# A DLRM interaction tower: a longer ring of high parts, layer 0 kept together, and more low parts on GpSimd

### What is the reference?

```python
e = jnp.stack([tbl_f[ids[:, f]] for f in range(39)], axis=1)   # (512, 39, 16)
x0 = xk = e
for idx, (W, b) in enumerate(params):          # W: (39, k, 128), k = 39, 64, 64
    z = relu(einsum('bhd,bkd,hks->bsd', x0, xk, W) + b[None, :, None])
    if idx != 2:
        xk = z[:, :64, :]
        direct.append(z[:, 64:, :])
    else:
        direct.append(z)
logit = sum(concatenate(direct, axis=1), axis=-1)
h = relu(concatenate([logit, dense_ctx], 1) @ W_top1 + b_top1)
h = relu(h @ W_top2 + b_top2)
y = h @ W_top3
```

### What does the change do?

Of the 16 low parts of a block GpSimd makes 12 in place of 8 and VectorE 4 in place of 8. The ring of highs has 3 slots in place of 2, and the slots of both rings are counted from 0 in every layer. VectorE makes its lows one group behind the products in place of two. All four groups of layer 0 stand at the end of layer 1. The sum over direct01 stands ahead of the first product of layer 2 in place of behind it. The transposes are at groups 2, 4, 7 and 9 in place of 4, 6, 8 and 10, and their copies go through a buffer of half the size in two stages, of which the second waits until the first is written to DRAM; the first stage is written between the loads of layer 2. The parts of the diff that only rename the search for the last user of a slot, and those on the first blocks, are cut.

```diff
@@ -38,17 +38,18 @@
 
 
 SPLIT = {0: {},
-         1: {1: "pool", 3: "dve", 5: "pool", 7: "dve", 9: "pool", 11: "dve", 13: "pool", 15: "dve"},
-         2: {1: "pool", 3: "dve", 5: "pool", 7: "dve", 18: "pool", 9: "dve", 11: "pool", 13: "dve"}}
+         1: {1: "pool", 3: "dve", 5: "pool", 7: "pool", 9: "pool", 11: "dve", 13: "pool", 15: "pool"},
+         2: {1: "pool", 3: "dve", 5: "pool", 7: "pool", 18: "dve", 9: "pool", 11: "pool", 13: "pool"}}
 P_RING, B_RING = 8, 4
-H_RING, L_RING = 2, 3
-LOW_LAG, PASS_LAG = 2, 2
-AHEAD, REST_AT = 3, 2
+H_RING, L_RING = 3, 3
+LOW_LAG, PASS_LAG = 1, 2
+AHEAD = 4
 LOW, MANY = 10, 21
 MID = 4
 
 
-TURN_AT = {4 + 2 * r: r for r in range(4)}
+TURN_AT = {2: 0, 4: 1, 7: 2, 9: 3}
+STAGE_AT = 6
 COPY_LAG = 2
 
 EVACUATE_LAG = {0: 2, 1: 2, 2: 0}
...
@@ -141,13 +142,13 @@
 
     def half(b):
 
-        two = layer(2, b)
-        return two[:REST_AT] + layer(0, b + 1)[AHEAD:] + two[REST_AT:] + with_next(b + 1)
+        return layer(2, b) + with_next(b + 1)
 
     def with_next(b):
 
         one, zero = layer(1, b), layer(0, b + 1)
-        return one[:-1] + zero[:1] + one[-1:] + zero[1:AHEAD]
+        assert len(zero) == AHEAD
+        return one[:-1] + zero[:1] + one[-1:] + zero[1:]
 
     def n_tiles(groups, what):
         return sum(what(g.layer, t) for g in groups for t in g.tiles)
...
@@ -159,7 +160,7 @@
 
 
 
-    prologue = apart(layer(0, 0)) + apart(layer(1, 0)) + layer(0, 1)[:AHEAD]
+    prologue = apart(layer(0, 0)) + apart(layer(1, 0)) + layer(0, 1)
     body = half(0) + half(1)
     tail = [g for g in half(0) if (g.layer, g.block) != (0, 2)] + layer(2, 1)
     HALF = len(half(0))
...
@@ -167,19 +168,17 @@
     for groups, ahead in ((prologue, len(body) - len(prologue)), (body, 0), (tail, 0)):
         for n, g in enumerate(groups):
             g.slot = 2 * (n + ahead) % P_RING
-        highs_before = lows_before = 0
-        if groups is prologue:
-            highs_before, lows_before = -n_tiles(prologue, split) % H_RING, -n_tiles(prologue, cut) % L_RING
         for g in groups:
+            if g.tiles[0] == 0:
+                highs = lows = 0
             for k, t in enumerate(g.tiles):
                 if split(g.layer, t):
-                    g.high_slot[k] = highs_before % H_RING
-                    highs_before += 1
+                    g.high_slot[k] = highs % H_RING
+                    highs += 1
                 if cut(g.layer, t):
-                    g.low_slot[k] = lows_before % L_RING
-                    lows_before += 1
+                    g.low_slot[k] = lows % L_RING
+                    lows += 1
         assert not n_tiles(groups[-max(LOW_LAG, PASS_LAG):], cut)
-    assert n_tiles(body, split) % H_RING == 0 and n_tiles(body, cut) % L_RING == 0
 
     class Run:
 
...
@@ -531,17 +535,13 @@
                     for t in tiles:
                         load_x0b(b, t)
 
-            def write_block(bt, i, rounds):
-                sp.wait_ge(s_x0t, rounds)
-                for twice in (1, 0):
-                    sp.dma_start(block_rows(bt * 2 + i)[twice * F:(twice + 1) * F, :],
-                                 x0t[:, i].rearrange("p d b -> p (d b)")).then_inc(s_dram, 16)
-
-            def write_x0(bt, rounds):
-
+            def write_stage(t, h):
+
+                sp.wait_ge(s_x0t, t * (D // 4) + 2 * h + 2)
                 for i in range(2):
-                    write_block(bt, i, rounds)
-
+                    for twice in (1, 0):
+                        sp.dma_start(block_rows(t * 2 + i)[twice * F:(twice + 1) * F, h * BANK:(h + 1) * BANK],
+                                     x0t[:, i].rearrange("p d b -> p (d b)")).then_inc(s_dram, 16)
 
             sp.wait_ge(s_wsum, 1)
             sp.wait_ge(s_dram_first, 2 * 16)
...
@@ -559,13 +559,15 @@
             def one_half(run, i, turned):
 
                 b = run.b0 + i
-                for n, g in zip(run.find(2, i), GROUPS[2]):
+                for at, (n, g) in enumerate(zip(run.find(2, i), GROUPS[2])):
                     sp.wait_ge(s_prod, run.products(n))
                     for t in g:
                         load_x0rep(b + 1, t)
+                    if turned is not None and at == STAGE_AT:
+                        write_stage(turned, 0)
                 if turned is not None:
-                    write_x0(turned, (turned + 1) * (D // 4))
-                    sp.wait_ge(s_dram, turned * 64 + 32)
+                    write_stage(turned, 1)
+                    sp.wait_ge(s_dram, turned * 128 + 32)
 
             with nc.Fori(0, BT - 1, engines=[mybir.EngineType.SP], hint_back_edge=True) as bt:
                 run = Run(body, bt)
...
@@ -683,7 +685,7 @@
             def copy_x0t(r, before):
 
                 act.wait_ge(s_turned, before + r + 1)
-                act.activation(x0t[:, :, 4 * r:4 * r + 4, :].rearrange("p i d b -> p d i b"),
+                act.activation(x0t[:, :, 4 * (r % 2):4 * (r % 2) + 4, :].rearrange("p i d b -> p d i b"),
                                spare[r % 2][0:F, :].rearrange("p (d i b) -> p d i b", d=4, i=2),
                                ACT.Copy).then_inc(s_x0t, 1)
 
...
@@ -772,7 +774,7 @@
                     for k, t in enumerate(g.tiles):
                         if split(l, t):
                             act.wait_ge(s_prod, run.products(n))
-                            user = run.nth_back(split, n, k, H_RING)
+                            user = run.high_user(n, k)
                             if user:
                                 u = run.same(user[0])
                                 act.wait_ge(s_high_pass, run.count(split, *user))
...
@@ -798,7 +800,9 @@
                         r = turn_at[n - COPY_LAG]
                         before = run.body_no + 1
                         if r == 0:
-                            act.wait_ge(s_dram, before * 64 - 32)
+                            act.wait_ge(s_dram_first, 2 * 16)
+                        if r % 2 == 0:
+                            act.wait_ge(s_dram, before * 128 - 96 + 32 * r)
                         copy_x0t(r, before * (D // 4))
 
             def mlp_part(part, n, banks):
...
@@ -962,6 +966,8 @@
                         for m in range(lows_made, n):
                             low_part(run, m)
                         lows_made = n
+                    if g.layer == 2 and g.tiles[0] == 0:
+                        sum01(run.block(n))
                     l, b, size = g.layer, run.block(n), len(g.tiles)
                     rows = ROWS[l][g.tiles[0]]
                     dst = prod[0:rows, g.slot:g.slot + size, :]
...
@@ -1002,9 +1008,6 @@
                     for m in range(lows_made, n - LOW_LAG + 1):
                         low_part(run, m)
                         lows_made = m + 1
-                    if not run.prologue and l == 2 and g.tiles == GROUPS[l][0]:
-                        sum01(b)
-
                     if n + 1 == len(run.groups):
                         if run.groups is body:
                             sum2(run.b0 + 1)
```

More of the change, by code:

```diff
@@ L212, in count, with back, high_user, low_user @@
             return first + n_tiles(self.groups[:n + 1], what) - rest
[L214 to L220, removed]
+        def back(self, n, k, fits):
+            for m in range(n, -1 if self.prologue else -len(pairs) - AHEAD, -1):
+                for i in reversed(range(len(self.same(m).tiles) if m < n else k)):
+                    if fits(self.same(m), i):
                         return m, i
             return None
-        def last_user(self, n, slot):
[L226 to L230, removed]
+        def high_user(self, n, k):
+            slot = self.groups[n].high_slot[k]
+            return self.back(n, k, lambda g, i: g.high_slot.get(i) == slot)
+        def low_user(self, n, k):
+            slot = self.groups[n].low_slot[k]
+            return self.back(n, k, lambda g, i: g.low_slot.get(i) == slot)
+        def last_user(self, n, slot):
+            return self.back(n, 0, lambda g, i: g.slot + i == slot)
         def same(self, m):
@@ L274, in cin_tower @@
         emb = sb("emb", [P, F, D])
-        turned = sb("turned", [P, 2 * D * BB])
-        x0t = turned[0:F, :].rearrange("p (i d b) -> p i d b", i=2, d=D)
+        turned = sb("turned", [P, D * BB])
+        x0t = turned[0:F, :].rearrange("p (i d b) -> p i d b", i=2, d=D // 2)
+        x0t_first = [block[0:F, :].rearrange("p (d b) -> p d b", d=D) for block in (turned, x0b[:, 0, :])]
         dense_t = turned[MAPS:MAPS + DENSE, 0:B]
@@ L579, in _ @@
             one_half(run, 0, None)
-            sp.wait_ge(s_prod, run.products(run.find(0, 1)[-1]))
+            sp.wait_ge(s_prod, run.products(-1))
             direct = P - MAPS
@@ L617, in lows_of @@
                     if pool_low(g.layer, t):
-                        user = run.nth_back(cut, n, k, L_RING)
+                        user = run.low_user(n, k)
                         if user:
@@ L700, in copy_turns @@
                     act.wait_ge(s_turned, r + 1)
```

(4 more changed lines are left out.)

### What does the profiler show before the change?

How to read it: one execution, slowest core, us unless ns; L and a number is a source line. 1 busy time by engine, 2 the same in 40 slices (tenths; PEclk the granted TensorE clock), 3 DMA queues, 4 the chain that set the end, 5 groups by cost and what they waited for, 6 DMA issues and landing times.

```text
span 713.3 us, 7612 instructions
## 1 busy us (share of the span) xinstructions
PE 671.3 (94%) x2047; PEld 371.9 (52%) x2047; DVE 576.1 (81%) x371; ACT 241.7 (34%) x314; POOL 322.4 (45%) x207
## 2 busy tenths in 40 slices
PE   6677989999989998999989998999989998999998
PEld 6533545555445545555545545555555544554455
DVE  7755969988799959897899959896989969994680
ACT  1223324251353225141443226242433235233321
POOL 6473883168455952188456852141222312230220
PEclk9888999999999999999999999999999999999999
DMA  7799959975599529974699429973799339930000
GB/s 206 177 245 236 249 156 237 238 192 166 118 229 235 168 77 236 235 211 124 152 233 238 145 75 236 235 209 101 171 232 245 114 95 240 247 82 0 0 1 0
DMA packets 50391, 121.01 MB, mean 170 GB/s; under 512 B 11234, under 2 KB 22844, under 8 KB 50261
## 3 DMA queue, kind: packets, MB, share of 16 engines
q1 hardware_dynamic: 42839, 115.88, 64.9%
q10 hardware_dynamic: 3212, 3.77, 1.6%
q0 software_dynamic: 4320, 1.11, 1.6%
HBM read 118.17 MB, written 4.91 MB: 173 GB/s over the span
## 4 chain that ended last, share of the span: by engine, by line
PE 69%; DVE 6%; DMA 6%; ACT 6%; issue 5%; SPq 5%; ACTq 1%; POOL 1%; DVEq 0%; POOLq 0%
PE banks L1103 65%; DVE prod L999 5%; SPq L516 3%; DMA x0b<-x_dram 3%; ACT high L783 3%; ACT banks L740 2%; DMA w_rows<-in_L_rec_w_dram 2%; DVE sums L919 1%; PE banks L1209 1%; DMA x_dram<-turned 1%; ACTq L462 1%; PE banks L1203 1%; PE banks L1202 1%; POOL low L622 1%; SPq L509 1%
## 5 line engine op out<-in xcount | busy, mean ns | idle before, releaser
L1103 PE MATMUL banks<-prod,w_whole 128*128 128x512 f32 (+1 forms) x928 | 432.2, 601 | 11.0 <-DVE prod L999 10.7
L999 DVE TENSOR_TENSOR prod<-x0rep,banks 128x2048 f32<-128x2048 f32 (+1 forms) x161 | 360.1, 2266 | 66.0 <-ACT banks L740 45.3
L622 POOL TENSOR_TENSOR low<-prod,high 128x1024 fp32r<-128x1024 f32 x64 | 158.6, 2478 | 316.0 <-ACT high L783 240.4
L1103 PEld LDWEIGHTS banks<-prod,w_whole 128*128 128x128 f32 (+1 forms) x928 | 176.6, 192 | 179.0 <-issue 158.5
L609 POOL DMA_INDIRECT emb<-in_tbl_dram,ids_sb x135 | 162.9, 1207 | 52.8 <-issue 32.4
L783 ACT ACTIVATE high<-prod 128x1024 fp32r<-128x1024 f32 x128 | 133.0, 1053 | 151.7 <-DVE prod L999 76.9
L1103 PE MATMUL banks<-high,w_high 128*128 128x512 f32 x256 | 124.3, 566 | 14.8 <-ACT high L783 14.6
L950 DVE TENSOR_TENSOR low<-prod,high 128x1024 fp32r<-128x1024 f32 x64 | 91.4, 1428 | 11.4 <-ACT high L783 10.5
L1103 PE MATMUL banks<-low,w_high 128*128 128x512 f32 x256 | 89.6, 441 | 2.9 <-DVE low L950 2.9
L1103 PEld LDWEIGHTS banks<-high,w_high 128*128 128x128 f32 x256 | 46.9, 190 | 80.1 <-issue 50.2
L740 ACT ACTIVATE banks<-banks,bias 64x512 f32<-64x512 f32 (+1 forms) x80 | 49.7, 647 | 99.7 <-PE banks L1103 98.8
(11 more groups left out here) (78 smaller groups left out, 182.2 us busy)
## 6 DMA issues: line engine op xcount, KB each, us to landing
x0rep<-x_dram SPq DMA_DIRECT2D x312, 256.0 KB, 10.7
x0b<-x_dram SPq DMA_DIRECT2D x49, 468.0 KB
x0a<-x_dram SPq DMA_DIRECT2D x7, 468.0 KB
emb<-in_tbl_dram,ids_sb POOLq DMA_INDIRECT x135
x_dram<-turned SPq DMA_DIRECT2D x12, 156.0 KB
w_cols<-in_L_rec_w_dram ACTq DMA_DIRECT2D x1, 760.5 KB
w_rows<-in_L_rec_w_dram ACTq DMA_DIRECT2D x1, 760.5 KB
x_dram<-turned ACTq DMA_DIRECT2D x4, 156.0 KB
```

The source lines that it names most:

```text
L622: pool.tensor_tensor(low[:, g.low_slot[k], :], prod[:, g.slot + k, :], high[:, g.high_slot[k], :].bitcast(F32), ALU.subtract).then_inc(s_l ...
L999: dve.tensor_tensor(dst, in0, in1, ALU.mult).then_inc(s_prod, 1)
L1103: mm = pe.matmul(z[l][:, cols], weights, data[:, cols], start=start, stop=stop)
```

### How fast was the old version?

| what | value |
|---|---|
| median of 3 runs | 719.97 us (717.44 to 720.01) |
| the profiled execution | 715.07 us, span 713.3 us, mean granted clock 0.983 |
| TensorE busy | 671.3 us, 94% |
| VectorE busy | 576.1 us, 81% |
| ScalarE busy | 241.7 us, 34% |
| GpSimd busy | 322.4 us, 45% |
| DMA | 121.01 MB, mean 170 GB/s |
| chain that ended last | PE 69%, DVE 6%, DMA 6%, ACT 6%, issue 5%, SPq 5% |

### Did it help?

The kernel now needs 2.8% more time.

The changed kernel takes 738.80 us (median of 4 runs, 738.09 to 741.11) against 719.67 us before in the same rounds: ratio 1.0278, 95% interval 1.0247 to 1.0309. It is slower by 19.1 us, where 708.5 us was forecast. The profiled execution took 739.24 us, with a span of 737.4 us.

A forecast was written before the change was run, and what follows sets the result against it. TensorE bounds the kernel, busy 671.3 of 713.3 us, so only waits can be won: 12.6 us less 2 us, plus 1 us from the prologue; 720.0 minus about 11.5 gives 708.5 us, 8 in 10 between 701 and 717.

The forecast's parts named there:

- the moved sum: Start of layer 2: VectorE's 1.93 us sum over direct01 goes into 6.53 us of idle time, so the second product comes sooner.
- the wait for the evacuation goes: Layer 2: TensorE's 1.5 to 1.9 us wait for a high ends; 1.8 us less in each of seven blocks, 12.6 us.
- The third slot for highs: Ring of highs: removes ScalarE's occasional wait for GpSimd, 11.9 us over two blocks, which TensorE felt once, as 1.24 us.
- the order: Turn from layer 0 to layer 2: TensorE gets 1.7 us more of layer 0 ahead of layer 2.
- TensorE's wait of 0.38 us for the high behind a stacked tile: Behind the stacked tile: 0.38 us stays, growing to about 1.0 us where the first copy of transposed rows comes in between.
- the 2 us set down for these: Loss taken off the gain: 2 us for three first copies of transposed rows and a little waiting for the staged write.
- The strongest way to the other side: GpSimd behind under gathers, or copy waiting on a load queue: TensorE loses 4 us in six blocks, about 731 us; slower 0.10.

### Why was the prediction wrong?

**The main cause, and the step that is missing: VectorE's lows one group behind the products.** The prediction put this constant at nothing, without a reason: it counted VectorE's place in layer 2 on from the moved sum and had no wait of VectorE behind it. But VectorE takes its instructions in program order: the product behind a low starts only when the low is made, however long that waits. With a lag of one it comes to each of its lows when the high, the stacked part or the slot in the ring of lows isn't there yet, and the product behind it, which it could make, has to wait. The longest stands are at the start of a layer, where ScalarE evacuates before it makes the high: 58.7 us in all for highs, 18.2 us for stacked parts and 9.9 us for slots, against 10.5, 11.5 and 0.8 us before. So VectorE's lead over TensorE went, and TensorE waited 23.8 us in all for products against 10.7 us. With the lag alone put back to two the kernel took 725.8 us in place of 738.8 us, and TensorE's waits for products were 9.9 us. The old kernel with nothing changed but the lag, two to one, took 741.8 us against 720.8 us. So in the changed kernel the lag makes 13.0 of the 19.1 us; in the old one it alone costs 21 us.

**The forecast that the wait for the evacuation goes held in every second block only.** The prediction reckoned that layer 0 is evacuated two groups behind its end, so that the first highs of layer 2 come first and TensorE's waits of 1.5 to 1.9 us a block end. Inside a loop body that is what happened, in three blocks. At the turn of the loop it is not: the evacuation comes no later than the last group of a body, the change makes layer 0's end the last group, and so 3.8 us of evacuation stands ahead of the first high. TensorE waits 2.63 us there, four times, and its waits for highs stayed at 15.1 us against 14.6 us. With the lag at two and the evacuation carried behind the first two highs of the next body, the kernel took 707.5 us and the waits for highs were 4.3 us. The step that failed is to count the block from the middle of a body and multiply by seven; the old kernel's trace has the wait in six blocks, 10.6 us together, and not 12.6 us in seven. The evacuation carried over with the lag still at one was not run.

**The third slot for highs.** It was said to end ScalarE's waits for GpSimd's lows. With the lag of one it didn't: ScalarE waited 23.9 us in 6 places, up to 4.1 us, against 29.9 us in 14 before. With the lag at two it was 6.8 us in 12, none over 0.8 us. No run has the third slot alone.

**The size of the gain, where both are mended, came near the forecast, in part by luck.** 11.5 us were forecast from the order, the moved sum and the third slot of highs; the kernel with the lag at two and the evacuation carried over gains 13.3 us by the medians (720.8 to 707.5 us), but 7.7 us between the spans of the two profiled executions (713.3 to 705.6 us), whose TensorE was busy alike (671.3 and 671.2 us). Its waits for highs fell by 10.3 us, where the forecast had 12.6 us. It also has the new share of the lows, which no run parts from the rest there. TensorE's wait of 0.38 us for the high behind a stacked tile was said to stay, and did (0.37 to 0.44 us). The copy of the transposed rows on ScalarE was said to stretch it to 1.0 us in three blocks: it came to 0.42 us, as TensorE makes its own transposes in the same group (0.60 us) and so wants the high that much later, and the staged write caused no visible wait of TensorE. So the 2 us set down for these were not lost.

**The strongest way to the other side named the wrong place.** It was said that GpSimd falls behind under gathers, or that ScalarE's later copy waits while the first staged write stands behind queued loads; 4 us in each of six blocks would be 732.5 us, not the 731 us given. GpSimd falls behind in the first blocks: the old kernel with 12 lows on GpSimd and no other change took 723.5 against 719.9 us, with 7.3 us of waits for its lows there. But the changed kernel with the old share of lows took 741.6 us, no better than with the new one, so the share isn't what cost the time. Nor is the place of layer 0's last group by itself: the changed kernel with it back inside layer 2 took 741.4 us. ScalarE stood idle ahead of none of its twelve copies in the changed kernel. VectorE's waits for loads of layer-0 operands did rise, from 9.8 to 19.8 us, but they were 18.7 us in the kernel of 707.5 us too, and 16.5 us in the old kernel with the lag of one, which has no staged write.

**Waits can cost more than their length.** TensorE's busy time rose by 5.8 us for the same matmuls. Behind the wait of 1.80 us ahead of a layer 0 (at 260.52 us) the eight layer-0 matmul entries took 5.39 us, and so they did behind one of 1.79 us at 424.58; behind the waits of 1.78 us at 181.66 and 345.35 they took 3.69 us. The stretches of the changed kernel around it (us, PE busy, PEld, DVE, ACT, POOL busy, granted clock, DMA share, GB/s):

```profile
258.00:261.00 3.00, 1.20 (x5) 0.55 (x4) 3.00 (x3) 0.00 (x0) 2.98 (x2) 1.00 0.34 70
261.00:264.00 3.00, 3.00 (x6) 1.37 (x5) 2.57 (x1) 0.00 (x0) 2.84 (x2) 0.64 0.67 239
264.00:267.00 3.00, 3.00 (x8) 1.47 (x8) 2.03 (x1) 0.00 (x0) 2.39 (x3) 0.79 0.50 162
267.00:270.00 3.00, 3.00 (x8) 1.33 (x7) 1.96 (x3) 0.68 (x1) 2.69 (x2) 1.00 0.07 20
```

TensorE was busy 1.20 of 3 us, and then ran for a while at the lower of its two levels, 1.2 in place of 2.4 GHz, so that the means are 0.64 and 0.79. Between 70 and 680 us the granted clock fell four times in the changed kernel, each time beside a wait of 1.79 to 3.93 us, and once in the kernel before, beside one of 1.93 us; other waits of the same length had no fall. Over the whole trace TensorE was busy at the lower level for 29.3 us, against 22.4 us before. At half the clock these 6.9 us more are an estimated 3.5 of the 5.8 us; where the others come from isn't shown. The Trainium skill (TensorE: Matmul & The Clock Gate, What's actually happening) says that a monitor sets the clock by how busy TensorE has been recently; this trace agrees, in that its falls stand beside waits. The prediction counted waits at their own length.

### What carries over to other kernels?

On an engine that works in program order, a lag between a producer's step and its follow-up is slack against the waits of the follow-up. Price a shorter lag by what the follow-up waits for (slots of a ring, parts of other engines), not by its busy time, and look at whether something that could run stands behind it. When the schedule of a software pipeline is moved, go through its ends too: a "two groups later" that is clamped at the end of a loop body becomes "at once" for whatever is moved to that end.

### What did the runs show of the hardware?

VectorE's product of two operands in SBUF (117x2048 float32) takes 2.28 us alone and up to 4.55 us beside a low of GpSimd. What decides is whether a low is running when the product starts. In the changed kernel 13 of these products began during one, and each ended 2.14 to 2.16 us after that low's end, whatever was left of it: the one at 253.66 beside a low that ended at 256.04 took 4.54 us, the one at 260.32 beside a low that ended at 261.41 took 3.25 us. Where the product began first (at 92.74) it took 2.29 us, and the low beside it took 3.67 us in place of 2.4 us. The product of the same length with one operand in PSUM (128x2048) stays at 2.27 to 2.29 us whatever GpSimd does. From 160 to 400 us of the changed kernel the trace has:

```profile
L1005 DVE TENSOR_TENSOR prod<-x0rep,banks x60: 2273/2279/2290, 157.8 to 393.6; 128x2048 f32<-128x2048 f32 x60
...
L1005 DVE TENSOR_TENSOR prod<-x0b,x0a x12: 1225/2768/4553, 174.8 to 352.6; 117x2048 f32<-117x2048 f32 x9, 117x1024 f32<-117x1024 f32 x3
```

(Columns: count, least, median and greatest ns, first and last start, forms.) The Trainium skill (GPSIMD Engine Reference, Specifications) says that GpSimd shares its SBUF interfaces with VectorE and that the two contend in VectorE's instructions with two SBUF inputs; the traces agree. The sum of the 28 layer-0 products was 56.5 us in the old kernel and 73.6 us in the changed one. Not all of that is the number of GpSimd's lows: with the new share alone the old kernel has 61.0 us, with the lag of one alone 64.4 us, as a lag moves which products meet a low. In return VectorE is relieved of 32 lows, 34.5 us of its busy time (91.4 to 56.9 us).
